# Second attention: slots read in place, scores ahead of the turning, residual ahead of the norm

**Profile.** One profiled execution on the slowest core, in us unless ns is written; L12 is line 12 of the kernel. 1 busy time (PEld: TensorE's weight loads), 2 busy tenths in 40 slices (PEclk: granted clock), 3 DMA queues, 4 the chain that ended last, 5 costly groups with the idle time before them and its releaser, 6 DMA issues. The chain is left out here.

```text
span 1167.0 us, 29533 instructions
## 1 busy us (share of the span) xinstructions
PE 1028.0 (88%) x7991; PEld 808.7 (69%) x7992; DVE 728.5 (62%) x2348; ACT 598.7 (51%) x1358; POOL 476.8 (41%) x590
## 2 busy tenths in 40 slices
PE   1899999999999996999999999966888888878996
PEld 1687777777777874777777777755666666645674
DVE  4667777778777774634444444333788878655664
ACT  3566667666666754435454454321444445453553
POOL 2445666656666542200000000005567776354554
PEclk9899999999999998999999999995999989987998
DMA  4113221111222112444444443324563332337542
GB/s 141 34 38 99 79 87 63 63 60 63 79 78 72 44 55 75 137 123 129 127 125 128 126 128 91 86 62 129 196 183 122 108 126 76 84 104 171 121 119 56
DMA packets 153542, 116.32 MB, mean 100 GB/s; under 512 B 87695, under 2 KB 141249, under 8 KB 153218
## 3 DMA queue, kind: packets, MB, share of 16 engines
q1 hardware_dynamic: 113234, 59.03, 18.8%
q10 hardware_dynamic: 29664, 27.05, 7.6%
q0 software_dynamic: 10576, 29.41, 7.4%
HBM read 51.82 MB, written 45.92 MB: 84 GB/s over the span
## 5 line engine op out<-in xcount | busy, mean ns | idle before, releaser
L1341 PE MATMUL a_out<-a_v_ones,a_probs 128*128 128x65 f32 x1024 | 138.6, 279 | 0.0
L1341 PEld LDWEIGHTS a_out<-a_v_ones,a_probs 128*128 128x128 f32 x1024 | 124.9, 192 | 14.7 <-issue 14.7
L523 POOL DMA_INDIRECT z_rows<-r_z_halves,r_slot_idx x96 | 95.8, 998 | 79.8 <-DVEq L505 31.9
L1867 POOL IOTA a_first_numbers<- 128x2 int32 x1 | 0.1, 129 | 298.3 <-POOLq L72 298.3
L908 ACT ACTIVATE a_probs<-a_scores,a_latent_bias,a_k_scales 128x256 f32<-128x256 f32 x128 | 65.3, 561 | 94.8 <-PE a_scores L1327 71.9
L1646 PE MATMUL a_front<-w_high,e_z_cols 128*128 (+1 forms) x416 | 89.0, 316 | 7.3 <-DMA e_z_cols<-z_rows 7.0
L1646 PE MATMUL a_scores<-w_high,e_z_cols 128*128 (+1 forms) x408 | 85.9, 312 | 1.7 <-DMA e_z_cols<-z_rows 1.7
L1666 PE MATMUL a_out<-w_high,e_hidden_high 128*128 (+3 forms) x309 | 84.5, 274 | 2.6 <-DVE e_hidden_low L1743 1.8
L1666 PE MATMUL a_out<-w_high,e_hidden_low 128*128 (+3 forms) x309 | 84.2, 272 | 0.0
L1666 PE MATMUL a_out<-w_low,e_hidden_high 128*128 (+3 forms) x309 | 84.1, 272 | 0.0
L1750 POOL DMA_INDIRECT a_y_chosen<-y_rows,a_slots x64 | 64.5, 1008 | 38.2 <-issue 22.9
(11 more groups left out here) (401 smaller groups left out, 3147.5 us busy)
## 6 DMA issues: line engine op xcount, KB each, us to landing
y_rows<-e_y_rows ACTq DMA_DIRECT2D x103, 128.0 KB
w_stage<-in_v ACTq DMA_DIRECT2D x64, 128.0 KB, 2.4
w_stage_first<-in_w SPq DMA_DIRECT2D x18, 352.0 KB
a_ctx_in<-in_ctx SPq DMA_DIRECT2D x32, 192.0 KB, 3.2
e_token_rows<-z_rows ACTq DMA_DIRECT2D x39, 129.0 KB, 2.1
z_rows<-padding_rows SPq DMA_DIRECT2D x16, 257.0 KB, 5.4
residual<-in_x SPq DMA_DIRECT2D x16, 256.0 KB, 2.9
z_rows<-r_z_halves SPq DMA_DIRECT2D x16, 256.0 KB, 2.2
```

Source lines behind the costliest of these rows:

```text
L523: pool.indirect_dma_start(self.rows, bass.IndirectOffsetOnAxis(ap=self.idx[p][:, k, t:t + 1], axis=0), self.zrow[p][:, t, :], None).then_i ...
L1341: ins = pe.matmul(O[t][:, h * (D + 1):(h + 1) * (D + 1)], pm[x][:, jt, t * P:(t + 1) * P], va[p][:, jt, h, :], start=i + x == 0, stop=i + ...
```

**Timings so far.**

| what | value |
|---|---|
| time, median of 3 | 1170.29 us (1169.89 to 1173.84) |
| profiled execution's own time | 1168.86 us |
| its span | 1167.0 us |
| PE busy | 1028.0 us (88%) |
| DVE busy | 728.5 us (62%) |
| ACT busy | 598.7 us (51%) |
| POOL busy | 476.8 us (41%) |
| first and last matmul of the second attention's scores (L2257) | 813.6 and 1000.7 us |

**Computes.**

```python
x = x + tanh(g_xattn[0]) * perceiver_attention(ctx, layernorm(x), mask)
x = x + tanh(g_ffn[0]) * moe_top2(layernorm(x))           # 8 experts, 2 chosen, 1 shared
# second attention, per batch
n = layernorm(x)
q, k, v = n @ Wq + bq, ctx @ Wk + bk, ctx @ Wv + bv
x = x + tanh(g_xattn[1]) * softmax(q @ k.T) @ v
x = x + tanh(g_ffn[1]) * moe_top1(layernorm(x))           # cosine router, 8 experts, gelu
```

**Change tried.** The copies of slots and probabilities go: the gathers and the additions read the tiles of the whole layer directly, which needs addresses known when the program is built, so the loop of VectorE and GpSimd is written out. A gather now waits only until its buffer was read. On TensorE the scores come ahead of the turning. On VectorE z_tokens goes into the choice, the scales into the slots, and the residual ahead of the norm, with the statistics behind it. On ScalarE the copy of v comes ahead of the router's pieces.

```diff
-def gather(pool, idx, k, t, rows, dst, done):
-    pool.indirect_dma_start(dst, None, rows, bass.IndirectOffsetOnAxis(ap=idx[:, k, t:t + 1], axis=0)).then_inc(done, 16)
+def gather(pool, slots, rows, dst, done):
+    pool.indirect_dma_start(dst, None, rows, bass.IndirectOffsetOnAxis(ap=slots, axis=0)).then_inc(done, 16)
...
# GpSimd
                 def fetch(n, p):
-                    pool.wait_ge(slots_ready, n + 1)
-                    pool.sem_inc(g["carried"], 1)
+                    pool.wait_ge(s1_x2, count(n - 1))
...
-                            gather(pool, idx[p], k, t, g["y0"], yk[p][:, k, t, :], gathered[p])
+                            gather(pool, g["SL0"][:, n * T + t, k:k + 1], g["y0"], yk[p][:, k, t, :], gathered[p])
...
-                over_batches(pool, -4, step, B - 5, stop=last)
+                for n in range(-4, last):
+                    step(n, n % 2)
...
# ScalarE
+                    if front:
+                        copy_v(n + 1, 1 - q)
                     if within(n - 2, B):
                         rt.act_exp(act, n - 2)
                     if tail:
...
-                    if front:
-                        copy_v(n + 1, 1 - q)
...
# VectorE
-                def slots(m, p):
-                    v.wait_ge(gathered[p], count((m - p) * 32))
-                    v.tensor_copy(pr[p][:], g["PR0"][:, ds(m * T, T), :])
-                    v.tensor_copy(idx[p][:].rearrange("p k t -> p t k"), g["SL0"][:, ds(m * T, T), :]).then_inc(slots_ready, 1)
...
-                    if within(n + 3, B):
-                        slots(n + 3, 1 - q)
+                    def beside_choice(i):
+                        if front and i < 2:
+                            x2_step(n + 2, q, i)
+                        elif tail and i == 2:
+                            rt.vector_z(v, m, XRTile(g["XR"], m))
+                        elif front and i > 2:
+                            x2_step(n + 2, q, i - 1)
...
+                    def beside_slots(i):
+                        if core and i < 2:
+                            scales(n, i)
...
-                    if tail:
-                        rt.vector_z(v, m, XRTile(g["XR"], m))
-                    if core:
-                        scales(n)
...
+                    if core:
+                        x3(n)
-                    if within(n + 2, B):
+                    if front:
                         pre_norm(n + 2)
                     if core:
-                        x3(n)
+                        rt.vector_stats(v, n, XRTile(g["XR"], n))
...
# TensorE
+                    if core:
+                        score(n, q)
                     if front:
                         turn(n + 1, 1 - q)
...
-                    if core:
-                        score(n, q)
```

More of the change, by code:

```diff
@@ L1770, in phase_layer1 @@
         wsq, wnorm = sb("wg_squares", [E, 16]), sb("wg_norms", [E, 1])
-        idx = [sb(f"slots{p}", [P, 2, T], I32) for p in range(2)]
-        pr = [sb(f"probs_chosen{p}", [P, T, 2]) for p in range(2)]
         st, mv, r1 = sb("stats", [P, T, 6]), sb("mean_var", [P, T, 2]), sb("rstd", [P, T])
@@ L1800, in phase_layer1 @@
         gathered = [sem(f"gathered{p}") for p in range(2)]
-        slots_ready, s1_x2, s1_stats, s1_rstd, s1_norm, s1_turned, s1_cols = (sem(f"s1_{x}") for x in ("slots", "x2", "stats", "rstd", "norm", "turned", "cols"))
+        s1_x2, s1_stats, s1_rstd, s1_norm, s1_turned, s1_cols = (sem(f"s1_{x}") for x in ("x2", "stats", "rstd", "norm", "turned", "cols"))
         proj_ready, freed_act, v_tokens, ones_ready = sem("proj_ready"), sem("proj_freed_act"), sem("v_tokens"), sem("ones_ready")
@@ L2072, in x2_step @@
                     if i < 4:
-                        ch.mark(v.scalar_tensor_tensor(ysh[p][:, t, :], yk[p][:, k, t, :], pr[p][:, t, k:k + 1], ysh[p][:, t, :], ALU.mult, ALU.add))
+                        ch.mark(v.scalar_tensor_tensor(ysh[p][:, t, :], yk[p][:, k, t, :], g["PR0"][:, m * T + t, k:k + 1], ysh[p][:, t, :], ALU.mult, ALU.add))
                     elif i == 4:
@@ L2101, in maxima, with scales @@
                     v.tensor_reduce(nmax[:], SC[:].rearrange("p (t s) -> p t s", t=T), AX.X, ALU.max, negate=True).then_inc(maxed, 1)
[L2103 to L2107, removed]
+                def scales(n, i):
+                    if i == 0:
+                        chains["core"] = Chain(v, d2, n * D2)
+                        v.wait_ge(expd, n + 1)
+                        chains["core"].mark(v.reciprocal(rs[:], esum[:]))
+                    else:
+                        chains["core"].wait()
+                        chains["core"].mark(v.tensor_scalar(rs[:], rs[:], g["gate"][:, 1:2], None, ALU.mult))
                 def x3(m):
-                    ch = Chain(v, d2, m * D2)
-                    ch.n = 2
+                    ch = chains["core"]
+                    ch.wait()
                     v.wait_ge(pv, m + 1)
@@ L2117, in x3 @@
                     assert ch.n == D2, ch.n
-                    rt.vector_stats(v, m, xr)
                 def step(n, q):
@@ L2122, in step @@
                     m = n - 1
-                    if within(n + 3, B):
-                        slots(n + 3, 1 - q)
+                    front, chosen = within(n + 2, B), within(n - 2, B)
+                    tabled = n == FULL_FROM + 3
+                    def beside_choice(i):
[5 more added lines that the diff above has]
+                            x2_step(n + 2, q, i - 1)
+                        if tabled:
+                            full_table.vector_link(v, i)
@@ L2125, in step @@
+                    def beside_slots(i):
+                        if core and i < 2:
+                            scales(n, i)
+                        if tabled:
+                            full_table.vector_link(v, 7 + i)
                     if core:
                         maxima(n)
[L2127 to L2132, removed]
@@ L2133, in step @@
-                    if within(n + 2, B):
-                        x2_mean_var()
-                    if tail:
-                        rt.vector_z(v, m, XRTile(g["XR"], m))
-                    if core:
-                        scales(n)
-                    if within(n - 2, B):
-                        rt.vector_slots(v, n - 2, q, prefix, table_beside_slots if isinstance(n, int) and n == FULL_FROM + 3 else None)
-                    if isinstance(n, int) and n == FULL_FROM + 2:
+                    if chosen:
+                        rt.vector_choose(v, n - 2, q, logits, beside_choice)
+                    else:
+                        for i in range(7):
+                            beside_choice(i)
@@ L2142, in step @@
+                    if front:
+                        x2_step(n + 2, q, 6)
+                        x2_mean_var()
+                    if chosen:
+                        rt.vector_slots(v, n - 2, q, prefix, beside_slots)
+                    elif core:
+                        scales(n, 0)
+                        scales(n, 1)
+                    if n == FULL_FROM + 2:
                         full_table.vector_numbers(v)
-                    if isinstance(n, int) and n == FULL_FROM + 3:
+                    if tabled:
@@ L2154, in step @@
                         router_joint(chains["router"])
-                over_batches(v, -4, step, B - 5, stop=last)
+                for n in range(-4, last):
+                    step(n, n % 2)
                 experts = ex.experts_on(v)
@@ L2181, in _ @@
                 rt.vector_choose(v, last - 2, 1, logits, beside_early)
-                scales(last)
+                scales(last, 0)
+                scales(last, 1)
                 x3(last)
+                rt.vector_stats(v, last, XRTile(g["XR"], last))
                 tile(1)
```

**Predicted.** No engine was plainly full in the second attention's period of about 12.75 us; GpSimd was expected to limit the gain. Savings of 4.4 and 3.2 us, together about 7.5, gave 1162.8 us, range 1154 to 1168.

**Outcome.** The kernel needs nearly the same time, 0.31% less.

The changed kernel takes 1166.31 us (median of 20 runs, 1162.52 to 1174.91) against 1170.29 before; the ratio is 0.9969 with a 95% interval of 0.9957 to 0.9982, so it is faster by 0.31%, 3.6 us (the medians differ by 4.0). That lies inside the range of the prediction and is about half of the 7.5 us that its sum gave.

What follows compares the result with a forecast made beforehand.

Steps and rivals of the forecast that it cites:

- hold the gain: Second attention: once VectorE and TensorE are shorter, GpSimd limits the saving, at about 12.35 us a batch.
- TensorE's wait for z_tokens: Second attention: 18.6 us in 13 batches, 1.4 us each, expected to go with z made early in the choice.
- TensorE's round: Second attention: TensorE's period per batch, expected near 11.9 us after about 0.4 and 0.2 us are given back.
- the term for GpSimd: Eleven batches with gathers and scatters: GpSimd's period falls to about 12.35 us, 0.4 saved each, 4.4 us.
- the wait for the tokens: GpSimd ahead of the scatter: 15.7 us in 11 cases, 0.4 above the 1.04 each expected to stay.
- The other term: Four batches of the second attention where GpSimd has less to do: some 0.8 us saved each, 3.2 us.

**Why the prediction was half right.**

**The main cause.** In the middle of the second attention the changed kernel goes round in GpSimd's own row of work: 13.02 us from one r_rstd (GpSimd's first operation of a step) to the next, against 12.96 before. The change freed VectorE and TensorE there and gained nothing, since its new orders lengthened GpSimd's operations by the 0.4 us a step that reading the slots in place had taken off GpSimd's row. What it gained, 3.6 us on the whole clock, the profiled executions show in the first steps: 5.0 us by batch 2. With two of the four gathers left out the changed kernel's step falls to 11.92 us, that of the kernel before only to 12.64. Before, the chain of these steps was VectorE's row, slot copies included, with TensorE's products between, and GpSimd's pieces 7% of it; GpSimd's row lay close behind, 0.25 us a step of waiting in it. With the slots read in place and the old orders the chain is already GpSimd's, at 12.56 us a step. So the change moved the limit from one engine to the other, and the new orders then made that one as long as the first had been.

**What was right.** The prediction said that GpSimd would hold the gain, and it does: in the changed kernel the named pieces of the chain over 870 to 909 us are all GpSimd's. It said that TensorE's wait for z_tokens would go; it is no longer among the waits. To a change within 0.5%, as it came, it had given a chance of 0.32. It put TensorE's round, with GpSimd out of the way, near 11.9 us; 11.92 was measured with two of the four gathers left out. That agreement is partly luck: over 870 to 906 us the chain of that run goes twice round by slots, scatters, low halves, r_rstd, z and additions, and only once through TensorE's turning and projection.

**The step that failed** is the term for GpSimd: about 12.35 us a step in eleven batches, 0.4 saved in each, 4.4 us. It kept all of GpSimd's operations at the length that they had before and took away only gaps; measured, the step grew by 0.06 us. The starts of its pieces, each to the start of the next, means of seven middle steps in us, show what became of it:

| GpSimd's row | before | slots in place alone | changed kernel | z ahead of additions |
|---|---|---|---|---|
| r_rstd to the first gather | 2.07 | 2.00 | 1.87 | 1.85 |
| four gathers | 4.98 | 4.92 | 5.11 | 5.31 |
| the attention's rstd to the first scatter | 2.31 | 2.06 | 2.06 | 2.06 |
| two scatters | 2.36 | 2.36 | 2.36 | 2.35 |
| low halves of z | 1.26 | 1.25 | 1.59 | 1.26 |
| sum | 12.98 | 12.59 | 12.99 | 12.83 |

With slots read in place and the old orders the forecast 0.4 us came true (12.98 to 12.59), 0.25 of it by the wait for the tokens ahead of the first scatter. The new orders took the same 0.4 us back: 0.34 in the low halves and 0.19 in the gathers, less 0.13 ahead of them. The reason for the low halves lies in one stretch of the changed kernel's timeline, VectorE first, then the second instruction of GpSimd's low halves:

```profile
886.56 0.72 DVE L2060 SCALAR_TENSOR_TENSOR a_y_shared<-a_y_chosen,probs,a_y_shared 128x256 f32<-128x256 f32 x1
887.20 0.16 DVE L452 TENSOR_REDUCE r_max<-r_logits 128x2 f32<-128x16 f32 x1
887.28 0.81 DVE L2060 SCALAR_TENSOR_TENSOR a_y_shared<-a_y_chosen,probs,a_y_shared 128x256 f32<-128x256 f32 x1
888.01 0.64 DVE L453 TENSOR_TENSOR r_equal<-r_logits,r_max 128x16 f32<-128x16 f32 x1
...
887.77 0.85 POOL L400 TENSOR_TENSOR r_z_halves<-r_z_tokens,r_z_halves 128x256 f16<-128x256 f32 x1
```

With the scores made first, VectorE no longer waits for them and begins its additions while GpSimd is still at the low halves. Both grow: the additions from 0.48 to 0.72 and 0.81 us, the small compare behind them from 0.17 to 0.64, the pair of low halves from 1.30 to 1.64. VectorE is not on the chain that ended last there; for GpSimd, the limit, it was the gain. The Trainium skill (SBUF — State Buffer, "Who interferes with whom") says that a VectorE instruction with two inputs in SBUF contends with a GpSimd instruction that reads SBUF. The trace agrees by these lengths, and with the additions put behind z, so that they can't meet, the low halves took 1.30 us again.

The gathers grow by a like meeting, as far as the traces show it. In the changed kernel the second gather begins while VectorE adds to the residual. Where over 0.15 us of that addition are left, the gather ends about 0.84 us after it. One step of the changed kernel and two of the kernel before, first the addition and then the gather:

```profile
891.40 0.75 DVE L2062 SCALAR_TENSOR_TENSOR residual<-a_y_shared,tanh_gates,residual 128x512 f32<-128x512 f32 x1
891.77 1.22 POOL L1750 DMA_INDIRECT a_y_chosen<-y_rows,slots  x1 [0.30 <-issue]
...
892.95 0.75 DVE L2075 SCALAR_TENSOR_TENSOR residual<-a_y_shared,tanh_gates,residual 128x512 f32 x1
893.53 1.01 POOL L1750 DMA_INDIRECT a_y_chosen<-y_rows,a_slots  x1 [0.30 <-issue]
...
958.37 0.75 DVE L2075 SCALAR_TENSOR_TENSOR residual<-a_y_shared,tanh_gates,residual 128x512 f32 x1
958.59 1.39 POOL L1750 DMA_INDIRECT a_y_chosen<-y_rows,a_slots  x1 [0.31 <-issue]
```

With 0.17 us of the addition left the gather takes 1.01 us, with 0.38 left 1.22, with 0.53 left 1.39. Of 46 gathers that begin beside this addition, from 845 to 985 us in six of the kernels, two don't fit: with over 0.7 us left they took 0.97 and 1.03. No run moved this addition alone, so it is a pattern and not shown as a cause.

**The other term**, 3.2 us for the four batches with little work on GpSimd at both ends, came out near in sum, 5.0 us gained by batch 2 and 1.2 lost from batch 11 to 14, but for another reason than freed engines. Before, GpSimd's gathers in the first steps stood behind the slot copies of VectorE, which stood behind VectorE's waits for gathered rows, for the norm and for TensorE's router weights. VectorE's copies ahead of the third batch's gathers, before:

```profile
804.00 0.17 DVE L2046 COPY a_wg_joint<-a_route 128x16 f32<-128x16 f32 x1 [1.17 <-PE a_route L2221]
804.32 0.17 DVE L2059 COPY a_probs_chosen<-probs 128x4 f32<-128x4 f32 x1
804.40 0.17 DVE L2060 COPY a_slots<-slots 128x4 int32<-128x4 int32 x1
```

Timeline of GpSimd before:

```profile
784.60 0.13 POOL L1867 IOTA a_first_numbers<- 128x2 int32 x1 [298.29 <-POOLq L72]
786.42 1.02 POOL L1750 DMA_INDIRECT a_y_chosen<-y_rows,a_slots  x1 [1.70 <-DVE a_slots L2060]
...
805.38 1.02 POOL L1750 DMA_INDIRECT a_y_chosen<-y_rows,a_slots  x1 [5.77 <-DVE a_slots L2060]
```

And after:

```profile
787.00 0.13 POOL L1865 IOTA a_first_numbers<- 128x2 int32 x1 [298.13 <-POOLq L72]
787.76 1.02 POOL L1750 DMA_INDIRECT a_y_chosen<-y_rows,slots  x1 [0.63 <-issue]
...
802.09 1.03 POOL L1750 DMA_INDIRECT a_y_chosen<-y_rows,slots  x1 [0.82 <-POOL a_rstd L1877]
```

From the IOTA the gathers of the third batch begin at 15.1 us instead of 20.8, with no wait for copies. With the slots in place alone batch 2 was 4.3 us ahead, with the new orders alone 3.5, with both 5.0: the two parts free the same start and don't add. Of the 5.0 us some 0.6 are lost in the middle steps and 1.2 from batch 11 to 14, which leaves 3.2 us at batch 14. Of the 1.2 us most lies in one place: the step from batch 13 to 14 takes 11.92 us with the new orders, alone or with the rest, and 10.88 without them; the scatter there waits 7.3 us for VectorE's slot numbers in the changed kernel and 6.3 us for ScalarE before.

Seen whole, reading the slots in place made the kernel faster by 0.51% (interval 0.30 to 0.73), the new orders alone by 0.09% (from 0.28% faster to 0.10% slower), and the two together by 0.31% (0.18 to 0.43). The intervals of the first and the last overlap, so that the orders cost anything on the whole clock is not shown; that they cost 0.4 us a step on GpSimd is, in the profiled executions.

**Left open**: what makes the first gather of a step last 1.24 us with the new orders and the copies kept, and 1.36 us with z ahead of the additions, instead of 1.03 us. It runs beside the same additions in runs where it grows and where it doesn't.

**What to carry to other kernels.**

Sum the row of every engine over one step, gaps of issue included, before crediting a freed engine with a shorter step. Where two rows are nearly equal, freeing one is worth no more than the distance to the other, here 0.4 us a step: at 41% busy over the whole span GpSimd was the limit of this stage after the change, and its only sign before was a row with almost no removable wait. When an order is changed so that an engine starts sooner, look at what its work will then run beside, above all VectorE's additions of two tiles beside GpSimd's elementwise work. One step of a timeline is a sample: the 12.75 us that the sum began from was one of the shorter steps, the mean of nine was 12.96.

**What was not expected of the hardware.**

A VectorE compare of 16 elements in each partition (L453) took 0.64 us instead of 0.17 beside GpSimd's low halves, and ended with them, so a small link of a dependent chain can wait as long as a large operation. Between the end of a small GpSimd operation and the first indirect gather lay 0.86 us in the changed kernel, 0.96 with the copies and their semaphore increment kept, and 1.04 before, with the loop on registers as well; 0.30 us lay between one gather and the next. In the changed kernel's 13.0 us step the gaps ahead of gathers and scatters are 0.86, 1.06 and four times 0.30, 3.1 us of no work at all.
